# A gated cross-attention and ternary feed-forward kernel: first row's waits and weight preparation placed anew

## What was changed

In the first row ScalarE waits for mask tiles 0, 1 and 2 each ahead of the high part that overwrites it (`T0`, `T1`, `T2`), no longer for all four ahead of the first; VectorE makes the bias of mask tile 3 ahead of the low part of `T1`, no longer ahead of the row. The sum of |W2| moves on ScalarE from key tile 5 of the first half to the last score piece. The sums' broadcasts `S1` and `S2` both go to key tile 4. The marks of W1 (where w is under minus the threshold), one VectorE comparison each, become two ScalarE operations each (`a0` to `a3`), the way that W2's marks `b` were made already, through the one buffer `under`; `MARKS` is their common order. What is left of a ternary step of W1 on VectorE is the second operation; `A0` and `A1` move from key tiles 4 and 7 of the first half, ahead of x's transposes, to key tile 10 behind them and to key tile 1 of the second half.

```diff
--- before.py
+++ after.py
@@ -92,16 +92,16 @@
 LAST_KEY = {2: ["O0"], 9: ["Y0"]}
 GELU_AT = 5
 
-FIRST_KEY = [{1: ["S1"], 4: ["A0"], 7: ["S2", "A1"],
-              11: ["b0"], 12: ["b1"]},
-             {3: ["A2", "b2"], 5: ["O0", "b3"], 8: ["A3"]}]
+FIRST_KEY = [{4: ["S1", "S2"], 6: ["a0"], 7: ["a1"], 10: ["A0"], 11: ["b0"], 12: ["b1"]},
+             {1: ["A1", "a2"], 3: ["b2"], 5: ["O0", "b3"], 6: ["A2"], 7: ["a3"], 9: ["A3"]}]
+
+MARKS = ["a0", "a1", "b0", "b1", "a2", "b2", "b3", "a3"]
 
 
 
 EXP_AT = {2: (13, 14), 3: (1, 4), 0: ("Y0", "O1")}
 FIRST_EXP_AT = (8, 9)
-W1_SUM_AT = 11
-W2_SUM_KEY = 5
+W_SUM_AT = (11, 15)
 CONTEXT_LAST_AT = 10
 SCALED_BIAS_AT = 14
 ROUND_AT = (8, 9, 10, 11)
@@ -130,7 +130,7 @@
     for h in range(2):
         order += sum(plan["key"][h].values(), [])
     order += plan["tail"]
-    return plan, [u for u in order if u[0] not in "NFEKAb"]
+    return plan, [u for u in order if u[0] not in "NFEKAab"]
 
 
 FIRST_PLAN, FIRST = uses(True, False)
@@ -480,12 +480,13 @@
                 if at.first:
                     for i in range(4):
                         tiles = slice(2 * i, 2 * i + 2)
-                        pool.wait_ge(mark_step, 2 * i + 1)
+                        step = MARKS.index(f"b{i}")
+                        pool.wait_ge(mark_step, 2 * step + 1)
                         nc.gpsimd.tensor_scalar(w2raw[:, tiles, :], w2raw[:, tiles, :],
                                                 thr[:, 1, 0:1], None, ALU.is_gt
                                                 ).then_inc(far_above, 1)
                         pool.wait_ge(far_above, i + 1)
-                        pool.wait_ge(mark_step, 2 * i + 2)
+                        pool.wait_ge(mark_step, 2 * step + 2)
                         nc.gpsimd.tensor_tensor(w2T[:, tiles, :], w2raw[:, tiles, :],
                                                 pair(far_below[:, i % 2, :]), ALU.subtract
                                                 ).then_inc(far_ready, 1)
@@ -722,7 +723,7 @@
                     second_product(at, int(name[1:]))
                 elif name[0] == "E":
                     end_product(at, int(name[1:]))
-                elif name[0] not in "KAb":
+                elif name[0] not in "KAab":
                     one(at, name)
 
             def second_product(at, i):
@@ -866,19 +867,22 @@
                                                w2raw[:].rearrange("p t d -> p (t d)"))[i], ACT.Abs,
                                      accum_out=wsum[:, i:i + 1]).then_inc(wsum_ready, 1)
 
-            def mark_tile(i):
-
-                if i == 0:
-                    act.wait_ge(e_free, Batch(0).use("S2") + 1)
-                else:
-                    act.wait_ge(mark_step, 2 * i)
-                nc.scalar.activation(pair(under[:]), w2raw[:, 2 * i:2 * (i + 1), :], ACT.Relu,
-                                     bias=thr[:, 1, 1:2], scale=-1.0).then_inc(mark_step, 1)
-                act.wait_ge(mark_step, 2 * i + 1)
+            def mark_tile(name):
+
+                of_w2, i, step = name[0] == "b", int(name[1:]), MARKS.index(name)
+                src = (w2raw[:, 2 * i:2 * (i + 1), :] if of_w2 else
+                       w1raw[:, :, D * i:D * (i + 1)])
+                dst, taken = (far_below, far_ready) if of_w2 else (below, tern_ready)
+                act.wait_ge(e_free, Batch(0).use("S2" if of_w2 else "S1") + 1)
+                if step > 0:
+                    act.wait_ge(mark_step, 2 * step)
+                nc.scalar.activation(pair(under[:]), src, ACT.Relu,
+                                     bias=thr[:, 1 if of_w2 else 0, 1:2], scale=-1.0
+                                     ).then_inc(mark_step, 1)
+                act.wait_ge(mark_step, 2 * step + 1)
                 if i >= 2:
-                    act.wait_ge(far_ready, i - 1)
-                nc.scalar.activation(far_below[:, i % 2, :], under[:], ACT.Sign
-                                     ).then_inc(mark_step, 1)
+                    act.wait_ge(taken, i - 1)
+                nc.scalar.activation(dst[:, i % 2, :], under[:], ACT.Sign).then_inc(mark_step, 1)
 
             def mask_to_bias(t):
 
@@ -933,11 +937,10 @@
                 if not at.first:
                     exps(b, 1, 0)
                     exps(b, 1, 1)
-                if at.first:
-                    for t in range(TT):
-                        act.wait_ge(mask_ready[t], 1)
                 for n in range(AHEAD, NS):
                     for name in at.plan["score"][n]:
+                        if at.first and name in ("T0", "T1", "T2"):
+                            act.wait_ge(mask_ready[int(name[1:])], 1)
                         one(at, name)
                     for share in range(2):
                         if at.first and n == FIRST_EXP_AT[share]:
@@ -946,8 +949,8 @@
                             exps(b, 2, share)
                     if at.first and n == CONTEXT_LAST_AT:
                         context_high(0, 3)
-                    if at.first and n == W1_SUM_AT:
-                        sum_of_weight(0)
+                    if at.first and n in W_SUM_AT:
+                        sum_of_weight(W_SUM_AT.index(n))
                     if at.first and n == SCALED_BIAS_AT:
                         scale_biases()
                     if n in ROUND_AT and not at.first:
@@ -956,8 +959,6 @@
                     for k in range(KT):
                         if h == 0 and k in EXP_AT[3]:
                             exps(b, 3, EXP_AT[3].index(k))
-                        if at.first and h == 0 and k == W2_SUM_KEY:
-                            sum_of_weight(1)
                         if h == 1 and k == 0:
                             attention_high(b, 0)
                         for name in at.plan["key"][h][k]:
@@ -977,8 +978,8 @@
                     hidden(at, int(name[1:]))
                 elif name[0] == "K":
                     columns_high(at.b + 1, int(name[1:]))
-                elif name[0] == "b":
-                    mark_tile(int(name[1:]))
+                elif name[0] in "ab":
+                    mark_tile(name)
                 elif name[0] not in "NFEA":
                     one(at, name)
 
@@ -1096,18 +1097,13 @@
                 i = int(name[1:])
                 src, dst = (a[:, :, D * i:D * (i + 1)] for a in (w1raw, w1T))
                 mark = below[:, i % 2, :].rearrange("p (a n) -> p a n", a=2)
-                if i == 0:
-
-                    dve.wait_ge(e_free, Batch(0).use("S1") + 1)
-                if i >= 2:
-                    dve.wait_ge(tern_ready, i - 1)
-                link(nc.vector.tensor_scalar(mark, src, thr[:, 0, 1:2], None, ALU.is_lt))
+                dve.wait_ge(mark_step, 2 * MARKS.index(f"a{i}") + 2)
                 nc.vector.scalar_tensor_tensor(out=dst, in0=src, scalar=thr[:, 0, 0:1], in1=mark,
                                                op0=ALU.is_gt, op1=ALU.subtract
                                                ).then_inc(tern_ready, 1)
 
             def one(at, name):
-                if name[0] == "b":
+                if name[0] in "ab":
                     return
                 if name[0] == "K":
                     columns_low(at.b + 1, int(name[1:]))
@@ -1274,7 +1270,6 @@
             first("bvo")
             mask_scores(0, 7)
             mask_to_bias(2)
-            mask_to_bias(3)
 
             def attention_low(b, h):
 
@@ -1348,6 +1343,10 @@
                     lambda: row_terms(b + 1))))
                 for n in range(AHEAD, NS):
                     for name in at.plan["score"][n]:
+                        if at.first and name == "T1":
+                            mask_to_bias(3)
+                        if at.first and name == "T2":
+                            dve.wait_ge(mask_ready[3], 1)
                         one(at, name)
                     if at.first and n % NCH == 0:
                         dve.wait_ge(mask_ready[n // NCH], 1)
```

## What the kernel has to compute

```python
def _ternary(w):
    scale = jnp.maximum(jnp.mean(jnp.abs(w)), 1e-08)
    w_t = jnp.clip(jnp.round(w / scale), -1.0, 1.0)
    return w + jax.lax.stop_gradient(w_t - w)
...
scores = jnp.einsum('bqd,bkd->bqk', q, k) * scale
scores = jnp.where(mask == 0, jnp.asarray(-1000000000.0, scores.dtype), scores)
probs = jax.nn.softmax(scores, axis=-1)
attn = jnp.einsum('bqk,bkd->bqd', probs, v)
return attn @ Wo + bo
...
h = jnp.einsum('bsd,fd->bsf', x, _ternary(W1)) + b1
h = jax.nn.gelu(h, approximate=False)
out = jnp.einsum('bsf,df->bsd', h, _ternary(W2)) + b2
...
x = x + jnp.tanh(g_xattn[0]) * _L0_xattn_ref(_layernorm(x), ctx_1024, ctx_1024, ..., mask_SxS2_ik0)
x = x + jnp.tanh(g_ffn[0]) * _L0_ffn_ref(_layernorm(x), W1, b1, W2, b2)
```

## The kernel as it stood

| | |
|---|---|
| time, median of 3 runs | 288.23 us (288.11 to 288.79) |
| profiled execution, its own time | 287.87 us |
| its span in the trace | 286.1 us |
| PE (TensorE) busy | 274.8 us, 96% |
| DVE (VectorE) busy | 210.1 us, 73% |
| ACT (ScalarE) busy | 172.8 us, 60% |
| POOL (GpSimd) busy | 70.3 us, 25% |
| PE busy from 30 to 35 us, 40 to 45 us, 55 to 60 us | 4.10, 4.44, 3.98 us |
| DVE busy in the same stretches | 4.35, 4.62, 4.37 us |
| ScalarE's sum of W2 (`wabs<-w2raw`) | 1.90 us, from 47.43 us |
| granted TensorE clock | 1.00 |

### One profiled run, no edit

The page is one execution under the profiler, slowest core; times in us unless marked ns, Lnnn a source line. Parts: engine busy times, 40 slices in busy tenths (PEclk is TensorE's granted clock), DMA queues, the critical chain, the costliest instruction groups (busy, mean ns, idle before and its releaser), DMA issues.

```text
span 286.1 us, 5440 instructions
## 1 busy us (share of the span) xinstructions
PE 274.8 (96%) x2012; PEld 266.5 (93%) x2012; DVE 210.1 (73%) x705; ACT 172.8 (60%) x322; POOL 70.3 (25%) x69
## 2 busy tenths in 40 slices
PE   5999899899999999999999999999999999999895
PEld 5999798799899999999999999999999999999894
DVE  3888899988975599797576489797676586445753
ACT  1777868680585986550393987560294987522752
POOL 1030860196210095000101086000102067002010
PEclk9999999999999999999999999999999999999999
DMA  6999415000600245100330164200250130000001
GB/s 190 354 306 376 164 41 190 1 2 0 202 29 2 73 148 195 38 2 0 122 112 2 37 183 144 87 2 1 64 167 2 37 110 2 1 3 0 0 8 67
DMA packets 22738, 24.81 MB, mean 87 GB/s; under 512 B 4020, under 2 KB 18872, under 8 KB 22712
## 3 DMA queue, kind: packets, MB, share of 16 engines
q1 hardware_dynamic: 21624, 24.20, 26.0%
q10 hardware_dynamic: 1088, 0.27, 0.4%
HBM read 22.37 MB, written 2.10 MB: 86 GB/s over the span
## 4 chain that ended last, share of the span: by engine, by line
PE 69%; DVE 10%; ACT 9%; SPq 5%; DMA 3%; issue 3%; DVEq 0%; ACTq 0%
PE acc L709 21%; PE s_ps L518 18%; PE e_ps L518 14%; PE e_ps L513 8%; PE acc L742 6%; ACT e_ps L922 3%; DMA c_raw<-in_ctx_dram 3%; ACT pt_hi L927 3%; SPq L379 2%; DVE pt_lo L1060 1%; ACT probs L842 1%; DVE pt_lo L1294 1%; ACT pt_hi L828 1%; SPq L376 1%; SPq L372 1%
## 5 line engine op out<-in xcount | busy, mean ns | idle before, releaser
L709 PE MATMUL acc<-pt_hi,c_hi 128*128 128x256 f32 (+1 forms) x208 | 61.0, 293 | 0.0
L709 PE MATMUL acc<-pt_hi,c_lo 128*128 128x256 f32 (+1 forms) x208 | 58.7, 282 | 0.0
L709 PE MATMUL acc<-pt_lo,c_hi 128*128 128x256 f32 (+1 forms) x208 | 58.7, 282 | 0.0
L518 PE MATMUL s_ps<-cT_hi,qT_hi 128*128 128x400 f32 (+1 forms) x128 | 47.5, 371 | 1.0 <-DVE cmax L1130 0.9
L1060 DVE TENSOR_TENSOR pt_lo<-e_ps,pt_hi 128x512 fp32r<-128x512 f32 (+1 forms) x64 | 36.9, 586 | 14.4 <-ACT pt_hi L828 13.6
L828 ACT ACTIVATE pt_hi<-e_ps 128x512 fp32r<-128x512 f32 (+1 forms) x64 | 31.6, 509 | 24.2 <-PE e_ps L513 21.8
L457 POOL TENSOR_TENSOR c_lo<-c_raw,c_hi 128x1024 fp32r<-128x1024 f32 (+1 forms) x16 | 31.2, 1984 | 56.5 <-ACT c_hi L850 43.4
L518 PE MATMUL s_ps<-cT_lo,qT_hi 128*128 128x400 f32 (+1 forms) x128 | 44.2, 345 | 0.0
L518 PE MATMUL s_ps<-cT_hi,qT_lo 128*128 128x400 f32 (+1 forms) x128 | 44.2, 345 | 0.0
L1130 DVE CUSTOM_DVE_ANT_0 probs<-s_ps,mbias 128x402 f32<-128x402 f32 (+1 forms) x64 | 36.5, 570 | 6.1 <-issue 6.1
L495 POOL TENSOR_TENSOR xr<-xr,tb 128x256 f32<-128x256 f32 x16 | 11.6, 748 | 116.6 <-DVE xn L1187 116.6
(11 more groups left out here) (142 smaller groups left out, 582.5 us busy)
## 6 DMA issues: line engine op xcount, KB each, us to landing
cT_raw<-in_ctx_turned_dram SPq DMA_DIRECT2D x12, 512.0 KB, 5.6
c_raw<-in_ctx_dram SPq DMA_DIRECT2D x4, 1536.0 KB
xr<-in_x_dram SPq DMA_DIRECT2D x4, 512.0 KB, 4.1
out_dram<-xr SPq DMA_DIRECT2D x7, 256.0 KB, 2.1
mask_i<-in_mask_SxS_ik_dram SPq DMA_DIRECT2D x4, 400.2 KB, 8.2
xl<-in_x_dram SPq DMA_DIRECT2D x3, 512.0 KB, 4.0
w1raw<-in_L_ffn_W_dram SPq DMA_DIRECT2D x1, 1024.0 KB, 10.7
w2raw<-in_L_ffn_W_dram SPq DMA_DIRECT2D x1, 1024.0 KB, 12.8
```

The lines of the kernel that those rows point to most:

```text
L518: ins = nc.tensor.matmul(ps, l, r, start=start and i == 0, stop=stop and i == len(parts) - 1)
L709: ins = nc.tensor.matmul(acc[h][:, d * D:(d + 1) * D], l, r, start=k == 0 and d == 0 and i == 0, stop=k == KT - 1 and d == DC - 1 and i == ...
```

## Forecast, written ahead of the run

TensorE, busy for 96% of the span, sets the end, so only its first-row gaps, about 2.6 us, can be won. 0.9 + 1.1 and some 0.2 to 0.6 make about 2.2 us: 288.2 - 2.2 = 286.0 us, range 285.1 to 287.4.

## Measured

New time over old: 0.9921, so faster.

The changed kernel takes 286.36 us (median of 7 runs, 285.85 to 286.78) against 288.66 us for the kernel before (7 runs beside them, 288.01 to 289.94). The ratio is 0.9921, 95% interval 0.9902 to 0.9941: 2.3 us faster. 286.0 us was forecast.

What follows compares the result with a forecast made beforehand.

Steps and rivals of the forecast that it cites:

- The score products' gaps close: First row: score products wait for VectorE to empty a bank, behind ScalarE's 2.33 us mask wait; gaps of 0.9 us go.
- The gap in front of the first query product closes: First row, wait for x's low part: two ternary steps move behind it on VectorE, 2.5 us for a 1.1 us gap.
- That nothing is given back behind the closed gaps: TensorE after the closed gaps: about 2.2 us of gain is kept because it runs on without gaps behind them.
- That the gap of 0.6 us hangs on the same backlog as the score products' gaps: First row on TensorE: the 0.6 us gap hangs on the same VectorE backlog, so much of it should go.
- The sum of W2 makes room for the marks: ScalarE ahead of x's high part: two marks of 0.71 + 0.63 us come, 1.90 us of sum goes; net 0.8 us more.
- The way to the other side: Marks wait for late thresholds, ScalarE holds x's high part, TensorE dry about 3 us: 289.2 us; slower by over 0.3%: 0.06.
- the rest: First-row gaps of TensorE besides the 0.9 and 1.1 us ones: some 0.2 to 0.6 us to be won.

## Looking back

### Why the time was right, and which steps were not

The prediction gave 286.0 us; 286.36 us was measured, 2.3 us under the kernel before. **The main cause is the mask part: with the waits for single mask tiles alone the kernel before became 1.3 us faster** (ratio 0.9954). The preparation of the weights alone gave 0.8 us (ratio 0.9971): it closes gaps of 1.66 us on TensorE's matmul row and opens one of 1.14 us and a small one of 0.20 us. The intervals of the two ratios overlap (0.9935 to 0.9973, 0.9952 to 0.9989), so that the mask part is the larger one rests on the traces: from the first score piece behind the prologue to the end they are 1.43 and 0.66 us shorter than that of the kernel before.

**The score products' gaps close: right.** The prediction held that ScalarE's wait of 2.33 us for the last mask tile, ahead of the first high part of the probabilities, stood behind TensorE's two gaps of 0.9 us in all. In the kernel before VectorE made two masks' biases and then waited for that high part, and TensorE's weight loads waited behind it:

```profile
28.35 1.06 DVE L1227 TENSOR_SCALAR mbias<-mask_i 128x1601 bf16<-128x1601 f16 x2
30.23 0.69 DVE L1060 TENSOR_TENSOR pt_lo<-e_ps,pt_hi 128x512 fp32r<-128x512 f32 x1 [0.83 <-ACT pt_hi L828]
...
31.48 0.19 PEld L518 LDWEIGHTS s_ps<-cT_hi,qT_hi 128*128 128x128 f32 x1 [0.98 <-DVE cmax L1130]
...
33.09 0.19 PEld L518 LDWEIGHTS s_ps<-cT_hi,qT_hi 128*128 128x128 f32 x1 [0.47 <-DVE cmax L1130]
```

Counted from the first score piece behind the prologue, the high part started 1.83 us earlier in the changed kernel (1.9 us forecast) and VectorE's low part 1.38 us earlier (1.2 us forecast), and both gaps were gone. With the masks alone changed, TensorE was 1.39 us earlier at the score piece behind these gaps, more than the 0.9 us listed. The masks' work is the same; what differs is the waits and the place of the last mask's bias on VectorE. How much each of these two is worth was not run.

**The gap in front of the first query product closes: right.** Two ternary steps of W1 stood on VectorE ahead of x's low part, and went behind it. x's low part started at 52.10 us, where it had been 54.60 us, and the gap of 1.1 us was gone; it stayed at 1.1 us where only the masks were changed. New places were enough for this: with W1's marks put back on VectorE there was no gap here either.

**That nothing is given back behind the closed gaps: wrong, the step that failed.** The prediction took the gain as kept because TensorE ran without gaps from there on. It read that from the kernel before, and did not ask what the moved work would stand in front of at its new place. W1's third mark on ScalarE (0.71 + 0.63 us) and its second ternary step on VectorE (1.18 us) landed between the second query product and its two parts, on which the next row's first score piece waits. TensorE had a new gap of 1.13 us there. With the two moved behind those parts the gap was gone and the kernel took 285.51 us. Of the 2.74 us that TensorE was early at the first query product, counted from the first score piece behind the prologue, 1.64 us were left one gap later.

**That the gap of 0.6 us hangs on the same backlog as the score products' gaps: wrong.** It kept its size (0.58 us) with the masks changed alone, and was gone with the weights changed alone. The order of the four `e_ps` banks tells why, though no run moved `S1` by itself: with the broadcast `S1` at key tile 1, the transposes `T9` get the bank of `T8`, whose low part VectorE had only just done (44.28 us, TensorE goes on at 44.33 us). With `S1` at key tile 4, `T9` gets the bank of `T7` and has no gap in any of the traces. With `S2` at key tile 4 too, the later transposes `T15` get the bank of `T12` and wait 0.20 us; with `S2` back at key tile 7 that wait was gone. A product of one column takes a bank out of the ring like any other.

**The sum of W2 makes room for the marks: of little weight.** The prediction set 1.90 us of sum taken away against 2.7 us of marks put in. With the sum and its broadcast at their old places only a gap of 0.44 us opened, and the time was 286.38 us. In the changed kernel ScalarE still waits 0.86 and 0.31 us there, and 1.2 us of the sum fit into that.

**The way to the other side did not come about.** Marks that wait for late thresholds were to hold x's high part and cost 3 us. The first mark waited 0.31 us.

**Why the number came out right all the same.** 0.9 + 1.1 us was foreseen for the two closed kinds of gap, with 0.2 to 0.6 us of the rest. The gain missed 1.1 us that were given back, and the gaps were worth more than listed, 2.74 us up to the first query product. A wait shows on TensorE's weight loads as 0.98 and 0.47 us where the matmul row says 0.75 and 0.15 us, as 1.28 where it says 1.10, and as 0.77 where it says 0.56, since a matmul's end is modelled:

```profile
44.33 0.42 PEld L513 LDWEIGHTS e_ps<-ident,probs 128*128 128x128 f32 x4 [0.77 <-DVE pt_lo L1060]
...
55.99 0.19 PEld L518 LDWEIGHTS e_ps<-xT_hi,m_hi 128*128 128x128 f32 x1 [1.28 <-DVE xT_lo L1060]
```

In the traces the changed kernel is 1.8 us shorter from that first score piece to the end, the measured time 2.3 us with an interval of 1.7 to 2.8 us. Of the 0.5 us between the two, 0.38 us may be VectorE's wait for the next row's x in the changed kernel's trace, which the trace with the masks alone does not have; the kernel before also varies, with medians of 288.33 and 288.09 us in other rounds. So the right sum was partly luck: a loss not seen, in part made up by terms read too small. With the loss seen, the same bookkeeping would have said 287.1 us.

The Trainium skill says in "Perfetto Trace Analysis", section "Identifying the Most-Contended Engine", that matmul busy time is no good measure of how close a kernel is to the roofline, because pipelined matmuls look smaller in the trace. Beside that stands what this case shows: the busy time of the same matmuls went from 274.8 to 275.2 us while the kernel became 2.3 us faster, and the waits are longer on the weight loads' row than on theirs.

**Moving the comparison to ScalarE was needed at these places, although not for the gap it stood in front of.** With W1's marks back on VectorE at the new places, the gap at the next row's first score piece grew from 1.13 to 3.19 us, and the kernel took 288.77 us in one execution at a granted clock of 1.0 (290.4 us in the median, with eight of eleven executions at 0.988 to 0.994). The gain of the whole change was lost. VectorE's comparison took 1.38 us there, ahead of the second query product's low part, where one took 0.48 us in the kernel before. Comparisons on VectorE with the second ternary step behind the query's parts were not tried.

### What to carry to other kernels

Work that is moved out of one gap lands in front of something: for every engine in order, name the first operation behind the new place that TensorE waits for, and count its slack before the gain is booked. One wait for several conditions should be split where each only guards its own buffer; here that, with the last mask's bias moved behind the first low part, gave 1.3 us with all the work still done. A small product in a ring of shared banks changes who waits for whom further on, so recount the ring when its place changes.

### What the hardware showed that was not expected

The same VectorE operations took quite different times by what GpSimd did beside them. The second operation of a ternary step took 0.74 or 0.75 us in most places, and 1.18 us at 60.06 us of the changed kernel, within GpSimd's work on W2; the small context low part (128x130) took 0.28 us in one kernel, 0.61 us and 1.14 us in others; the comparison took 0.48 and 1.38 us. GpSimd's own comparison took 1.56 us at best and 2.55, 2.76 or 3.45 us beside busy VectorE. The Trainium skill says in "SBUF — State Buffer", section "Who interferes with whom", that a VectorE instruction with two SBUF inputs contends with a GpSimd instruction that reads SBUF, and that the order of issue decides which of the two blocks. The step and the context's low part have two such inputs, and their slow cases agree, but not every overlap was slow: with the step moved behind the query's parts both that low part (0.28 us) and the step (0.75 us) ran at full speed from starts inside GpSimd's reported span of 2.55 us, and such spans are rough. The comparison has one such input and was slow all the same. No run isolated any of this. It may have cost time here: the step in front of the query's low part took 0.43 us more than elsewhere, ahead of a gap of 1.13 us.

The kernel with the longest gap of TensorE (3.19 us) was also the one with a mean granted clock of 0.988 to 0.994 in eight of eleven executions. The kernel before, with no gap over 1.1 us from 20 to 95 us, showed 0.994 in one of 29 (290.85 us). Whether the gap brings this about was not tested.
